# A decoder layer with 64 experts: GpSimd splits the context table in the third quad of heads instead of the first

## The edit

The place of `halves` in GpSimd's list goes from 2.3 to 9.3. In the sorted list it stood right before `biased` of the second sequence and now stands right behind it; nothing else changes its order on any engine. The next piece of GpSimd after both is a norm step of the third sequence, at 18.

```diff
-MASKS = 5.2
+MASKS, HALVES = 5.2, 9.3
...
-    early = [(begin + 0.01, "q_biases", 0, "", 0), (begin + 0.02, "zero", 0, "", 0), (begin + 0.03, "fills", 0, "", 0), (2.3, "halves", 0, "", 0)]
+    early = [(begin + 0.01, "q_biases", 0, "", 0), (begin + 0.02, "zero", 0, "", 0), (begin + 0.03, "fills", 0, "", 0), (HALVES, "halves", 0, "", 0)]
```

## What the kernel has to compute

```python
x = x + attention(layernorm(x))          # 4 x 256 tokens, width 256, 16 heads of 16, causal, ALiBi
h = layernorm(x)                         # the middle layer: "expert" chosen by token id
for e in range(4):                       # ctx: 4 x 256 x 256, used as gate, up and down weights
    g, u = silu(h @ ctx[e].T), h @ ctx[e].T
    y = einsum("bsf,df->bsd", g * u, ctx[e])
    out = where(expert_ids == e, y, out)
x = x + out
x = x + mixture(layernorm(x))            # 64 experts, top 8, silu(x w1) * (x w3) @ w2, float32
```

## Where the time went without the edit

| | before |
|---|---|
| median of 3 runs | 438.31 us (435.21, 438.31, 439.95) |
| profiled execution, its own time | 438.3 us |
| its span | 436.0 us |
| mean granted TensorE clock | 0.926 |
| PE busy | 357.6 us (82%) |
| PEld busy | 290.7 us (67%) |
| DVE busy | 263.1 us (60%) |
| ACT busy | 180.2 us (41%) |
| POOL busy | 189.1 us (43%) |

### One profiled run, no edit

One profiled execution on the slowest core, in us unless ns is written; L12 is line 12 of the kernel. 1 busy time (PEld: TensorE's weight loads), 2 busy tenths in 40 slices (PEclk: granted clock), 3 DMA queues, 4 the chain that ended last, 5 costly groups with the idle time before them and its releaser, 6 DMA issues. The chain is left out here.

```text
span 436.0 us, 8485 instructions
## 1 busy us (share of the span) xinstructions
PE 357.6 (82%) x2521; PEld 290.7 (67%) x2521; DVE 263.1 (60%) x1189; ACT 180.2 (41%) x596; POOL 189.1 (43%) x230
## 2 busy tenths in 40 slices
PE   8666779887789868767843999999999999998195
PEld 8444547666556645546633999998989899987173
DVE  3674455777757977775678465654545454543177
ACT  3357446545635565431120034444444344434251
POOL 4640022013374137526737436655656566564200
PEclk9689779998989999988985899999999999999689
DMA  7999600000122402219953489999998999981497
GB/s 223 398 362 351 195 0 2 2 1 2 39 96 71 147 27 102 77 24 385 407 234 115 121 269 333 325 295 313 319 315 283 311 288 294 291 267 38 193 425 256
DMA packets 47948, 89.38 MB, mean 205 GB/s; under 512 B 7303, under 2 KB 30362, under 8 KB 46880
## 3 DMA queue, kind: packets, MB, share of 16 engines
q1 hardware_dynamic: 40416, 71.52, 49.2%
q0 software_dynamic: 7488, 17.33, 10.8%
HBM read 61.55 MB, written 30.93 MB: 212 GB/s over the span
## 5 line engine op out<-in xcount | busy, mean ns | idle before, releaser
L574 POOL DMA_INDIRECT picks_dram<-OB,IS x92 | 90.5, 984 | 70.0 <-ACT OB L675 38.8
L554 POOL DMA_INDIRECT slots_dram<-RW,IX x64 | 63.4, 991 | 30.5 <-issue 18.0
L617 ACT ACTIVATE PR<-ps,MN 128x128 f32<-128x128 f32 (+1 forms) x128 | 46.2, 425 | 57.0 <-DVE MN L1090 57.0
L1169 DVE TENSOR_TENSOR HT<-ps,SG 128x128 f32<-128x128 f32 x92 | 26.8, 291 | 66.3 <-ACT SG L667 65.5
L805 PE MATMUL ps<-C,PR 128*128 128x128 f32 x192 | 36.0, 302 | 28.8 <-ACT PR L617 28.5
L774 PE MATMUL ps<-CS,XS 128*128 128x512 f32 x192 | 52.4, 413 | 2.9 <-issue 2.8
L524 POOL TENSOR_SCALAR VE<-MV 128x1 f32<-128x1 f32 x24 | 5.8, 242 | 111.2 <-DVE MV L963 111.1
L805 PEld LDWEIGHTS ps<-C,PR 128*128 128x128 f32 x192 | 23.5, 151 | 41.5 <-ACT PR L617 39.3
L881 PE MATMUL ps<-XRT,WB 128*128 128x128 f32 x360 | 47.6, 275 | 0.3 <-DVE XRT L1152 0.3
L667 ACT ACTIVATE SG<-ps 128x128 f32<-128x128 f32 x92 | 25.0, 276 | 55.1 <-PE ps L881 55.1
L1152 DVE COPY XRT<-ps 128x256 f32<-128x256 f32 x92 | 38.8, 422 | 14.3 <-PE ps L867 12.9
(11 more groups left out here) (155 smaller groups left out, 648.1 us busy)
## 6 DMA issues: line engine op xcount, KB each, us to landing
WB<-in_w_all SPq DMA_DIRECT2D x45, 384.0 KB, 5.2
XR<-slots_dram SPq DMA_DIRECT2D x92, 136.0 KB, 4.2
WA<-in_w_all SPq DMA_DIRECT2D x27, 384.0 KB, 4.8
slots_dram<-ZERO SPq DMA_DIRECT2D x1, 8704.0 KB, 37.1
G<-picks_dram SPq DMA_DIRECT2D x8, 1024.0 KB, 11.7
WE<-in_w_all SPq DMA_DIRECT2D x12, 384.0 KB, 4.6
WL<-in_w_all SPq DMA_DIRECT2D x8, 384.0 KB, 10.7
picks_dram<-OB,IS POOLq DMA_INDIRECT x92, 4.6
```

The costliest lines, as they stand in the source:

```text
L554: pool.indirect_dma_start(out=slots_dram, out_offset=bass.IndirectOffsetOnAxis(ap=IX[:, t, k:k + 1].bitcast(U32), axis=0), in_=RW[:, t, :] ...
L574: pool.indirect_dma_start(out=picks_dram, out_offset=bass.IndirectOffsetOnAxis(ap=IS[:, i:i + 1].bitcast(U32), axis=0), in_=OB[:, i, :], i ...
L617: act.activation(PR[:, n % 2, lo:hi], ps[:, n % GO, lo:hi], ACT.Exp, bias=MN[:, n % 4, c:c + 1], scale=-1.0).then_inc(s_ex, 1)
```

## On the chip

New time over old: 1.0088, so slower.

The changed kernel takes 440.0 us (median of 20 runs, 437.82 to 448.76) against 436.85 us (20 runs, 434.11 to 439.95). The ratio is 1.0088, 95% interval 1.0064 to 1.0111: slower by 0.9%, or 0.0088 x 436.85 = 3.8 us. Two of the changed kernel's 20 runs (444.53 and 448.76 us) lie over 1.5% above its fastest and are left out of the ratio. The profiled execution took 441.54 us, its span is 439.3 us, and its mean granted clock 0.921.

The account below looks back on a forecast made before the run. VectorE, working through the heads one after another, was taken to bound the first 40 us, with GpSimd off the path. -0.7 + 2.0 = +1.3 us on 438.3 gave 439.6; forecast 439.5 us, between 437.0 and 441.8.

Parts of the forecast that it names:

- The change gives back 0.7 us: Bias ahead of the first quad's last head no longer waits for GpSimd: 0.55 us instead of 1.27, 0.72 us on the path.
- The place of the split: On GpSimd, additions to X start about 2.3 us earlier, ending near 25.3 us; the split then covers 25.3 to 32.3 us.
- Sum: -0.7 + 2.0: 0.7 us given back at the bias, 2.0 us lost by masks ahead of the sixth head's minimum: +1.3 us.
- If they wait as the bias does: Masks, coming at 26.8 us into GpSimd's first subtraction, wait until it ends at 28.8 us: 2.0 us lost on the path.
- Later bias instructions may lose up to 1.5 us more: VectorE's later biases may lose up to 1.5 us more beside the split, mostly where VectorE has slack.
- Carried to the end: The +1.3 us lasts to the kernel's end since the heads follow each other: 438.3 + 1.3 = 439.6 us.
- The stated way to "not slower": Small masks run beside GpSimd untouched, later biases wait in idle time; only the 0.7 us gain stays: 437.6 us.

## Review

### Why the prediction was right in its direction and range, and too small in its main term

The forecast was 439.5 us in a range of 437.0 to 441.8, from a sum of 1.3 us slower than before, and within 1%. The measured 440.0 us lies in the range, but the loss against before was 0.88% or 3.8 us, three times the forecast. That the time itself was met to 0.5 us is luck: the sum started from 438.3 us, the median of three runs, and 20 runs of the kernel before gave 436.85, so a start 1.5 us too high made up for most of a loss 2.5 us too small.

- **Main cause.** Most of the loss is VectorE's masks waiting for GpSimd's split of the table. In the late place the split covers 25.7 to 32.6 us, and the seven small mask instructions, which stand on the path ahead of the sixth head's minimum, take 5.88 us instead of 0.81. That is +5.1 us; less the 1.07 us gained ahead of them it makes +4.0 us at the sixth head, and 3.8 us was measured at the end. With the masks alone moved behind the split, the split staying late, the kernel took 436.3 us, 0.9993 of before. With the split left early and the masks alone moved to it, they took 3.5 us and the ratio was 1.0049 (1.0013 to 1.0085). The totals tie only a part of the loss to the masks: moving them out of the way gave 0.95% with the late split and 0.39% with the early one, so 0.56% or 2.4 us goes with the meeting, and the other 1.4 us is within what these intervals leave open.
- **"The change gives back 0.7 us", right.** The bias instruction ahead of the fourth head's minimum took 0.55 us again instead of 1.27, and that minimum came 0.73 us earlier; by the fifth head the gain was 1.07 us. The further 0.3 us are the scores of the second quad, which TensorE made in 1.33 instead of 1.66 us, at a granted clock of 0.83 instead of 0.50 as they began.
- **The place of the split, right.** The additions to X came 2.3 us earlier, as forecast, and the split ran from 25.7 to 32.6 us where 25.3 to 32.3 was forecast; this execution started 0.5 us later.
- **"Sum: -0.7 + 2.0", the term that was mis-sized.** The prediction let the masks wait once, for the end of the first subtraction. In the trace they waited three times, for three GpSimd instructions in a row: one or a few of them got through between two GpSimd instructions, and the next one waited for the whole following instruction (2.26, 1.01 and 2.32 us). The 2.0 us should have been 5.1. Reading the wait was right, but it was priced per group and not per instruction. In the early-split kernel with the masks moved to the split the same count held: two GpSimd instructions were left, and the masks took 3.5 us.
- **"If they wait as the bias does", right in kind.** The biases and the masks have all their operands in SBUF; the minimum, whose large operand is in PSUM, kept 0.30 and 0.47 us beside the same instructions. The Trainium skill has a rule for this in "SBUF — State Buffer", section "Who interferes with whom": VectorE and GpSimd share a port pair, held for a whole instruction; a VectorE instruction contends if it has two SBUF inputs and the GpSimd instruction reads SBUF, or if it runs in a mode that uses both ports, otherwise not. The traces agree where they can show it: the bias (two SBUF inputs) was stretched to 1.67 us beside a subtraction, and the minimum (one) was not stretched. The masks' instructions with one SBUF input waited too (2.26 and 1.01 us in the changed kernel, 2.24 us with the masks at the early split); in which mode they ran, no run here shows.
- **"Later bias instructions may lose up to 1.5 us more": did not happen.** By the time the masks were through, the split was over, and the biases behind them took 0.55 us each. With the masks out of the way they did wait (1.67 and 0.79 us), and at no cost that was resolved: that kernel took 0.9993 of before.
- **"Carried to the end", right in the changed kernel's trace.** Counted from the same early instruction, the lag was +4.0 us at the sixth head, +5.8 at the first transposes of attention's output, +4.8 at the first table product and +4.1 at the start of the experts. It need not be so: with the masks moved to the early split the lag was 3.1 us at those transposes and 0.2 us at the start of the experts. The 1.8 us between the first two come mostly from TensorE: after about 5 us of idle time it was granted 0.50 (1.2 GHz), and its query product took 3.62 us instead of 1.97. With 32 useless transposes in the idle time the clock stayed at 1.00 (2.4 GHz) and the product took 1.97 us, but the kernel took 440.18 us, 1.0094 of before. The low clock came without the masks' wait as well: with the masks moved out of the way the product took 3.75 us, and the lag of 1.6 us behind it was gone by the first table product. So that piece was not seen in the total. Where it is given back was not shown.
- **The stated way to "not slower"**, that the small masks run beside GpSimd untouched, is refuted by the 0.16 us instructions that took over 2 us.

### What to carry to other kernels

When GpSimd runs long SBUF instructions back to back, look at what VectorE does beside each: a chain of tiny SBUF-only instructions can pay one whole GpSimd instruction after another, however little work it holds. Price such a meeting at up to the remaining length of the GpSimd work, not as one wait; seven instructions were enough to meet three GpSimd instructions here. Put long GpSimd work beside VectorE instructions that read PSUM or beside its waits for TensorE, and move tiny bookkeeping away from it: here the place of the masks was worth 0.95% with the late split.

### What the runs showed of the hardware beyond what was expected

- An instruction of 8 elements per partition waits as long as one of 384: two of the masks' instructions (lines 938 and 941) took 2.26 and 2.32 us instead of 0.17, beside subtractions of 2.36 and 2.35 us.
- Between two GpSimd instructions 0.1 us or less apart, VectorE gets a turn, but often for very few instructions: after the first mask instruction's 2.26 us one of 158 ns got through, then the next waited for a whole cast. GpSimd waits too: one of its casts took 1.37 us instead of 1.04 beside a bias, and one of its two additions to X took 1.23 us instead of 0.72 beside a bias that kept its 0.55 us.
- Which VectorE instruction pays hangs on where GpSimd is when it comes. In the kernel before with late masks, whose second subtraction began at 23.64 us instead of 22.21, the bias ahead of it lost only 0.2 us and the two instructions of the norm that follows, with one SBUF tensor each, took 2.76 us instead of 0.72.
- TensorE's granted clock was 0.50 for some microseconds in the early part of every trace here, with the masks' wait and without it, and holding it up at one place with useless work gave no gain that these runs resolve (1.0094 of before, against 1.0088).
